# Layer 2's update, its norm and layer 3's node products in one phase, with two matrices folded into those of the gates

### Which function is being tuned?

```python
# L1: feat_in = h @ W_in.T + b_in, feat_out = h @ W_out.T + b_out
a_in = _seg_mean(feat_in[src], dst, N)
a_out = _seg_mean(feat_out[dst], src, N)
a = jnp.concatenate((a_in, a_out), axis=1)
gi = a @ w_ih.T + b_ih
gh = h @ w_hh.T + b_hh
r = jax.nn.sigmoid(i_r + h_r)
z = jax.nn.sigmoid(i_z + h_z)
n = jnp.tanh(i_n + r * h_n)
h = (1.0 - z) * n + z * h
...
x = x + h
h = jnp.maximum(_layernorm(x, axis=-1), 0.0)
# L2: means of x[src] by (dst, edge type), times rel_w (7 matrices), and by node type
out = out + m * (x @ root_w[t].T + root_b[t])      # 4 types
```

### What does the change do?

The four phases become one, `middle`, with no barrier inside. At its start W_in and W_out are each multiplied with the part of w_ih that follows them, and the biases become the rows of a matrix that one more product adds for each block, gated by whether a node has incoming or outgoing edges. Then some 70 turns (50 blocks and lags of up to 20 turns) are written out with constant addresses. In a turn each engine works on several blocks: gates of a recent one, norm by groups of ten blocks, and relation products 18 blocks behind. Transposes read the resident arrays with no staging copy, and the gates are read from PSUM. The norm uses bn_stats and bn_aggr, and one activation applies scale, shift and Relu. The relation products have one set of three banks instead of two. `rows_of` runs the parts of an engine in the order given.

```diff
-    def gru(self):
+    def middle(self):
...
+        last = lambda n: n % GN == GN - 1 or n == nb - 1
+        group = lambda n: n // GN
+        groups = -(-nb // GN)
+        LAG = GN + 5
...
+            psT = [self.ps(f"mid_pt{j}", c) for j in range(2)]
+            psG = [self.ps(f"mid_pg{j}", c) for j in range(2)]
+            psR = [self.ps(f"mid_pr{j}", c) for j in range(3)]
+            psH = self.ps("mid_ph", c)
...
+                for n_ in range(nb):
+                    hold(sp, q["rows_kept"], 2 * n_ + 2)
+                    sp.dma_start(table[n_], rows[n_ % 2][:]).then_inc(sent[n_ % 2], 16)
...
+                for k, m in enumerate((w_in, w_out)):
+                    mm(psR[k][:, 0:N3], m, wi[:, k, :], start=True, stop=True).then_inc(q["joint_ps"], 1)
+                pe.wait_ge(q["made"], 5)
+                pe.wait_ge(q["constant"], 1)
+                mm(psR[2][0:C, 0:N3], b_in[:], wi[:, 0, :], start=True, stop=False)
+                mm(psR[2][0:C, 0:N3], b_out[:], wi[:, 1, :], start=False, stop=False)
+                mm(psR[2][0:C, 0:N3], unit[:], const[0:1, 0:N3], start=False, stop=True)
+                mm(psR[2][0:C, N3:4 * D], unit[:], const[0:1, N3:4 * D], start=True, stop=True).then_inc(q["joint_ps"], 1)
+
+                def turn(i):
+                    hold(pe, q["turned"], i - 1)
+                    for k, a in enumerate((self.acc[:, i, 0:D], self.aux2[:, i, 0:D], h_of(i))):
+                        m = nc.tensor.transpose(psT[i % 2][:, k * D:(k + 1) * D], a, self.ident[:])
+                    m.then_inc(q["turned_ps"], 1)
+
+                def product(i):
+                    if i == 0:
+                        pe.wait_ge(q["joint"], 4)
+                        pe.wait_ge(q["loaded"], 16 * 5)
+                    hold(pe, q["asked"], i - 1)
+                    hold(pe, q["turned"], i + 1)
+                    o, a = psG[i % 2], turned[:, i % 2, :]
+                    mm(o[:, 0:4 * D], gate[0:C, i, :], bias[:], start=True, stop=False)
+                    mm(o[:, 0:2 * D], a[:, 2 * D:N3], wh[:, 0:2 * D], start=False, stop=False)
+                    mm(o[:, N3:4 * D], a[:, 2 * D:N3], wh[:, 2 * D:N3], start=False, stop=False)
+                    mm(o[:, 0:N3], a[:, 0:D], joint[:, 0, :], start=False, stop=False)
+                    mm(o[:, 0:N3], a[:, D:2 * D], joint[:, 1, :], start=False, stop=True).then_inc(q["product"], 1)
+
+                def turn_h(i):
+                    hold(pe, q["normed"], i + 1)
+                    hold(pe, q["h_turned"], i)
+                    nc.tensor.transpose(psH[:, 0:D], h_of(i), self.ident[:]).then_inc(q["h_turned_ps"], 1)
+
+                def product_h(i):
+                    hold(pe, q["h_turned"], i + 1)
+                    hold(pe, q["rows_kept"], 2 * i)
+                    hold(pe, q["biased"], i)
+                    for k, (a, b) in enumerate(((0, half), (half, R), (R, R + W))):
+                        m = mm(psR[k][:, 0:b - a], h_turned[:, i % 2, :], w[:, a:b], start=True, stop=True)
+                    m.then_inc(q["h_product"], 1)
+                self.rows_of(nb, LAG + 5, [(0, turn), (1, product), (LAG + 1, turn_h), (LAG + 3, product_h)])
...
+                for k in range(2):
+                    hold(act, q["joint_ps"], k + 1)
+                    a.activation(joint[:, k, :], psR[k][:, 0:N3], ACT.Copy).then_inc(q["joint"], 1)
+                hold(act, q["joint_ps"], 3)
+                a.activation(bias[:], psR[2][0:C, 0:4 * D], ACT.Copy).then_inc(q["joint"], 1)
+
+                def copy(i):
+                    hold(act, q["product"], i - 1)
+                    hold(act, q["turned_ps"], i + 1)
+                    a.activation(turned[:, i % 2, :], psT[i % 2][:, 0:N3], ACT.Copy).then_inc(q["turned"], 1)
+
+                def gates(i):
+                    hold(act, q["updated"], i - 1)
+                    hold(act, q["product"], i + 1)
+                    a.activation(rz[:, i % 2, :], psG[i % 2][:, 0:2 * D], ACT.Sigmoid).then_inc(q["gates"], 1)
+
+                def candidate(i):
+                    hold(act, q["asked"], i + 1)
+                    a.activation(n[:, i % 2, :], t[:, i % 2, :], ACT.Tanh).then_inc(q["candidate"], 1)
+
+                def root(i):
+                    if last(i):
+                        g_ = group(i)
+                        hold(act, q["variance"], g_ + 1)
+                        a.activation(rstd[:, g_ * GN:i + 1], rstd[:, g_ * GN:i + 1], ACT.Sqrt).then_inc(q["root"], 1)
+
+                def norm(i):
+                    hold(act, q["scales"], group(i) + 1)
+                    a.activation(h_of(i), x_of(i), ACT.Relu, scale=rstd[:, i:i + 1], bias=shift[:, i:i + 1])\
+                        .then_inc(q["normed"], 1)
+
+                def copy_h(i):
+                    hold(act, q["h_product"], i - 1)
+                    hold(act, q["h_turned_ps"], i + 1)
+                    a.activation(h_turned[:, i % 2, :], psH[:, 0:D], ACT.Copy).then_inc(q["h_turned"], 1)
+
+                def keep(i):
+                    hold(act, sent[i % 2], i // 2 * 16)
+                    hold(act, q["h_product"], i + 1)
+                    for k in range(2):
+                        a.activation(rows[i % 2][:, k * half:(k + 1) * half], psR[k][:, 0:half], ACT.Copy)\
+                            .then_inc(q["rows_kept"], 1)
+                self.rows_of(nb, LAG + 5, [(LAG + 4, keep), (LAG + 2, copy_h), (0, copy), (1, gates), (2, candidate),
+                                           (3, root), (LAG, norm)])
...
+                v.tensor_tensor(gate[0:C], flags_turned[:].rearrange("p (o n) -> p o n", o=1).broadcast_to([C, nb, P]),
+                                here[:].rearrange("p (b o) -> p b o", o=1).broadcast_to([C, nb, P]), ALU.mult)\
+                    .then_inc(q["joint"], 1)
...
+                def ask(i):
+                    j, o = i % 2, psG[i % 2]
+                    hold(dve, q["gates"], i + 1)
+                    hold(dve, q["updated"], i - 1)
+                    v.tensor_tensor(t[:, j, :], rz[:, j, 0:D], o[:, N3:4 * D], ALU.mult).then_inc(q["reset"], 1)
+                    hold(dve, q["reset"], i + 1)
+                    v.tensor_tensor(t[:, j, :], t[:, j, :], o[:, 2 * D:N3], ALU.add).then_inc(q["asked"], 1)
+
+                def update(i):
+                    j = i % 2
+                    hold(dve, q["candidate"], i + 1)
+                    v.tensor_tensor(t[:, j, :], h_of(i), n[:, j, :], ALU.subtract).then_inc(q["less"], 1)
+                    v.tensor_tensor(x_of(i), x_of(i), n[:, j, :], ALU.add).then_inc(q["plus"], 1)
+                    hold(dve, q["less"], i + 1)
+                    v.tensor_tensor(t[:, j, :], t[:, j, :], rz[:, j, D:2 * D], ALU.mult).then_inc(q["kept_part"], 1)
+                    hold(dve, q["kept_part"], i + 1)
+                    hold(dve, q["plus"], i + 1)
+                    v.tensor_tensor(x_of(i), x_of(i), t[:, j, :], ALU.add).then_inc(q["updated"], 1)
+
+                def moment(i):
+                    hold(dve, q["updated"], i + 1)
+                    hold(dve, q["moments"], i - 1)
+                    v.bn_stats(stats[:, i % 2, :], x_of(i)).then_inc(q["stats"], 1)
+                    hold(dve, q["stats"], i + 1)
+                    v.bn_aggr(moments[:, i, :], stats[:, i % 2, :]).then_inc(q["moments"], 1)
+                    if last(i):
+                        own_ = slice(group(i) * GN, i + 1)
+                        hold(dve, q["moments"], i + 1)
+                        v.tensor_scalar(rstd[:, own_], moments[:, own_, 1], EPS_LN, None, ALU.add)\
+                            .then_inc(q["variance"], 1)
+
+                def scale(i):
+                    if last(i):
+                        own_, k = slice(group(i) * GN, i + 1), group(i) + 1
+                        hold(dve, q["root"], k)
+                        v.reciprocal(rstd[:, own_], rstd[:, own_]).then_inc(q["inverse"], 1)
+                        hold(dve, q["inverse"], k)
+                        v.scalar_tensor_tensor(shift[:, own_], moments[:, own_, 0], -1.0, rstd[:, own_], ALU.mult,
+                                               ALU.mult).then_inc(q["scales"], 1)
+
+                def root_bias(i):
+                    hold(dve, q["h_product"], i + 1)
+                    hold(dve, types[K - 1], i - 1)
+                    v.tensor_tensor(g[:, i % 2, :], psR[2][:, 0:W], rb[:], ALU.add).then_inc(q["biased"], 1)
+
+                def root_add(i):
+                    hold(dve, q["biased"], i + 1)
+                    for k in range(K):
+                        v.scalar_tensor_tensor(x_of(i), g[:, i % 2, k * D:(k + 1) * D], own[:, k, i:i + 1], x_of(i),
+                                               ALU.mult, ALU.add).then_inc(types[k], 1)
+                        hold(dve, types[k], i + 1)
+                self.rows_of(nb, LAG + 6, [(LAG + 4, root_bias), (2, ask), (3, update), (3, moment), (4, scale),
```

(162 more changed lines are left out.)

### What did one profiled run look like?

The page is one execution under the profiler, slowest core; times in us unless marked ns, Lnnn a source line. Parts: engine busy times, 40 slices in busy tenths (PEclk is TensorE's granted clock), DMA queues, the critical chain, the costliest instruction groups (busy, mean ns, idle before and its releaser), DMA issues. The chain is left out here.

```text
span 7328.8 us, 139448 instructions
## 1 busy us (share of the span) xinstructions
PE 4974.0 (68%) x23150; PEld 4489.2 (61%) x23151; DVE 4006.0 (55%) x12484; ACT 1560.7 (21%) x3946; POOL 4765.4 (65%) x4270
## 2 busy tenths in 40 slices
PE   3999999937777764555554534688777757777665
PEld 2988888837777764444444432347777756666564
DVE  7555555565555551111111116676666667888888
ACT  3000000010000002222222213430000006666664
POOL 0776666517777768888888870017777755777774
PEclk9999999965555556656666656885555559999998
DMA  2433333316666656666666664045565535666665
GB/s 64 102 93 86 86 86 87 81 54 185 179 187 187 188 159 108 109 107 108 109 107 108 109 97 129 6 164 159 155 158 155 158 108 168 195 198 198 193 194 151
DMA packets 791771, 966.43 MB, mean 132 GB/s; under 512 B 116384, under 2 KB 475168, under 8 KB 791616
## 3 DMA queue, kind: packets, MB, share of 16 engines
q1 hardware_dynamic: 502384, 645.86, 28.9%
q0 software_dynamic: 235136, 287.46, 23.2%
q10 hardware_dynamic: 54096, 31.69, 1.6%
HBM read 722.35 MB, written 242.20 MB: 132 GB/s over the span
## 5 line engine op out<-in xcount | busy, mean ns | idle before, releaser
L1348 POOL DMA_INDIRECT t_out<-two_sums,aux x880 | 1367.9, 1554 | 301.8 <-issue 170.8
L690 POOL DMA_INDIRECT aux<-t_rel,aux x831 | 835.4, 1005 | 787.5 <-DVE aux L1208 534.6
L690 POOL DMA_INDIRECT two_sums<-t_gat,two_sums x831 | 825.3, 993 | 583.2 <-DVE h_norm L989 246.1
L718 POOL DMA_INDIRECT two_sums<-t_sent,two_sums x880 | 906.4, 1030 | 364.4 <-issue 340.0
L1390 PE MATMUL so_pe<-h_norm,aux 128*128 x1760 | 569.9, 427 | 813.6 <-DVE aux L745 813.6
L690 POOL DMA_INDIRECT aux<-t_h,aux x831 | 821.1, 988 | 437.1 <-DVE aux L1208 176.9
L1390 PEld LDWEIGHTS so_pe<-h_norm,aux 128*128 128x128 f32 x1760 | 468.4, 322 | 870.9 <-issue 870.9
L1183 PE MATMUL in_sum_p<-aux 128*128 x1760 | 687.2, 494 | 362.9 <-POOLq L689 318.7
L1183 PE MATMUL rel_sum_p<-aux 128*128 x1760 | 685.5, 494 | 132.6 <-POOLq L689 110.8
L1422 DVE COPY aux<-scatter_rows 128x4 int32 (+1 forms) x220 | 40.4, 184 | 1296.0 <-DMA t_out<-two_sums,aux 1296.0
L926 PE MATMUL ge_po<-h_norm 128*128 128x136 f32 x1760 | 703.8, 505 | 57.6 <-DVE h_norm L989 55.0
(11 more groups left out here) (289 smaller groups left out, 10526.4 us busy)
## 6 DMA issues: line engine op xcount, KB each, us to landing
two_sums<-t_relrow SPq DMA_DIRECT2D x440, 256.0 KB
two_sums<-t_srcrow SPq DMA_DIRECT2D x220, 256.0 KB
t_sel<-aux SPq DMA_DIRECT2D x220, 256.0 KB
aux<-t_relrow SPq DMA_DIRECT2D x220, 256.0 KB
aux<-t_srcrow SPq DMA_DIRECT2D x220, 256.0 KB
t_selT<-two_sums SPq DMA_DIRECT2D x220, 256.0 KB
two_sums<-t_selT SPq DMA_DIRECT2D x220, 256.0 KB
two_sums<-in_edge_t SPq DMA_DIRECT2D x880, 64.0 KB
```

The source lines that it names most:

```text
L690: nc.gpsimd.indirect_dma_start(rows[:, r % R, :], None, table, bass.IndirectOffsetOnAxis(idx[:, r:r + 1], 0))\
L718: self.nc.gpsimd.indirect_dma_start(rows[:, at.k % R, :], None, table, bass.IndirectOffsetOnAxis(idx[:, at.k:at.k + 1], 0))\
L1348: nc.gpsimd.indirect_dma_start(self.t_out[r % TABLES], bass.IndirectOffsetOnAxis(idx[:, r:r + 1], 0), sums[:, r, :], None, compute_op=ALU. ...
```

### How long did it take before?

| | |
|---|---|
| median of 3 runs | 7320.61 us (7319.26 to 7326.31) |
| profiled execution, its own time | 7330.56 us |
| its span | 7328.8 us |
| busy, share of the span | TensorE 68%, weight loads 61%, VectorE 55%, ScalarE 21%, GpSimd 65% |
| instructions recorded | 139,448 |
| DMA | 966.43 MB, mean 132 GB/s |

### What did the forecast say?

TensorE was taken to bound the merged phase: 64 + 206 + 65 = 335 us of turns, plus about 18 at the start and 5 at the end, 358 against 418. That is 60 us less: 7260 us, range 7232 to 7300.

### What happened to the run time?

Change in run time: -1.3%.

The changed kernel takes 7222.67 us (median of 3 runs, 7222.36 to 7224.2) against 7320.61: a ratio of 0.9865, 95% interval 0.9842 to 0.9887. The profiled execution took 7222.67 us, its span is 7220.9.

A forecast was written before the change was run, and what follows sets the result against it.

The forecast's parts named there:

- the sign: Whole kernel: faster by over 0.2%, chance 0.92; within 0.2%, 0.05; slower, 0.03.
- That TensorE would bound the turns: Merged phase: TensorE has 3,584 columns a block, 6.25 us; VectorE at about 5.1 us and ScalarE about 3 stay below.
- The turn with both products, 6.25 us,: Middle of the merged phase: 33 turns run gates and relation products, 6.25 us each, 206 us in all.
- The gates-only turns: Start of the merged phase: for 18 turns only gates run, 3.57 us each, 64 us in all.
- 1.75 ns a column: TensorE's price in old gates (3.33 us for 1,920 columns) and relation products (2.7 us for 1,536), transposes counted as columns.
- The ramp: End of the merged phase: 17 turns of relation products alone, about 3.8 us each, waiting for two evictions; 65 us.
- Start and end: Merged phase: about 18 us for loads, joint matrices and the low clock at the start, 5 us for the last store.
- Waits chained across four engines: Strongest way to a slower kernel: engines in written order add 1.8 us to every turn, about 7345 us; slower, 0.03.

### Why the forecast had the sign right and the size wrong

**The main cause.** The old phases left TensorE standing still or waiting: at each phase start, in the norm, and inside each block. The change makes one stream of it, in which the relation products of one block fill the time that another block's gates take in ScalarE and VectorE. The stretch from the first weight load to the first gather of layer 3 went from 418.6 to 326.6 us. TensorE's own stream shrank less: at the prices measured in the changed kernel (1.68 ns a column, 0.11 us a transpose) the old products need an estimated 50 x 6.0 = 300 us and the new 50 x 5.61 = 280 us. So about 20 of the 92 us are less work, and the other 72 are time that TensorE spent beside this stream, idle, waiting or at its low clock. These runs divide the gain (the stretch is from one profiled execution each, the whole kernel is a median):

| what | stretch | whole kernel |
|---|---|---|
| kernel before | 418.6 us | 7320.6 us |
| its three product phases written out, not looped | 400.7 us | 7298.7 us |
| and the staging copies taken out | 388.3 us | 7289.4 us |
| the new single phase, but all gates before all relation products | 391.6 us | 7279.5 us |
| the change | 326.6 us | 7222.7 us |

So in this code the interleaving carries the gain. Without it the merged phase takes about as long as the four old phases written out and freed of their copies; with it the stretch is 65 us shorter, about 5 of them a low clock that lasted longer at the start of the other execution, and the whole kernel 57 us. Writing out brought 17.8 us, taking out the copies 12.4 us.

What the merging saves by itself (node products 49 us, norm 33 us) was lost again when nothing ran beside the relation products: from the last gates to the gather they took 217 us, against 138 in the old phase with two sets of banks. Two things make them slow there. Each product waits until both evictions of the one before have emptied the only set of banks. And in the order in which TensorE's and ScalarE's parts are written, each product stands behind a transpose that waits for a copy, and that copy stands behind the same evictions. In the order as written this second wait would stay with two sets of banks; no run separates the two.

The comparison therefore doesn't show that interleaving beats every other arrangement. If the relation products of the single phase ran at the old phase's 2.48 us a block instead of 4.12, its 391.6 us would be about 310. That is an estimate, and no run tried it, but it is less than the 326.6 us of the change.

**That TensorE would bound the turns** was right. It is busy 20.00 of 20 us in turns with gates. With the bias product cut from 512 to 128 columns (the biases of two gates and a part of the third left out) a turn with both products fell from 5.61 to 4.97 us, which is 384 columns at 1.67 ns. VectorE, forecast at 5.1 us a block, was busy 3.9 us a turn there, and ScalarE 2.8 us for the forecast 3.

**The turn with both products, 6.25 us,** was the step that failed: it took 5.61 us, and 33 such turns are 21 us less than forecast. The gates-only turns took 3.13 us instead of 3.57, another 8 us. Both had been priced at 1.75 ns a column, read as phase time divided by the columns of matrices and transposes. That number held two errors. It charged a transpose like 128 matrix columns, 0.22 us, where 0.11 us pass. And it took a TensorE that was busy 18.3 and 19.3 of 20 us for one that was never kept waiting: the gates took 3.40 us a block for a stream of 2.91, with a wait of 0.67 us for the staging copy on every second block, and the relation products 2.78 us for 2.47, since VectorE's looped additions set their pace. (The forecast's 3.33 and 2.7 us, counted from records in a window, are slightly below these starts.) Taking the copies out shortened gates and norm by 13 us, and writing the loops out shortened the relation products to 2.48 us a block. The Trainium skill warns against the second reading in Trainium Kernel Development and Optimization, Performance Expectations: "matmul busy time (the `TensorMatrix` row) is a bad metric for how close a kernel is to roofline, because matmuls are pipelined"; this case agrees: in the old gates TensorE is 92% busy at 86% of the stream's rate (2.91 of 3.40 us). The change takes away the causes of both waits, so the old phases' pace was no price for the new turns.

**The ramp,** the turns at the end in which only relation products run, was right in kind and nearly in size. The forecast gave 3.8 us a turn, by the wait for the evictions alone. The last turns of the changed kernel show that wait by itself, since no transposed block is left to copy: 4800.85 - 4797.08 = 3.77 us. The turns before them took 4.12 us, since the copy of the next transposed block stands behind both evictions on ScalarE:

```profile
4789.06 0.30 PE L1581 MATMUL mid_ph<-ident,h_norm 128*128 128x128 f32 x1 [1.39 <-ACT two_sums L1629]
...
4793.18 0.30 PE L1581 MATMUL mid_ph<-ident,h_norm 128*128 128x128 f32 x1 [1.39 <-ACT two_sums L1629]
...
4797.08 2.60 PE L1588 MATMUL mid_pr<-aux,two_sums 128*128 128x448 f32 x6 [1.18 <-ACT aux L1635]
4800.85 2.60 PE L1588 MATMUL mid_pr<-aux,two_sums 128*128 128x448 f32 x6 [1.18 <-ACT aux L1635]
```

For 17 turns that is 5 us more than forecast. These turns cost 28 us over the 2.48 us that the old phase, written out, took for a block: the largest loss left in the phase.

**Start and end** were put at 23 us and took about 18: 12 us from the first load to the first transposes, 6 from the start of the last evictions to the first gather.

**Waits chained across four engines,** the way to a slower kernel, would have added 1.8 us to every turn; they added nothing measurable where gates run, as the turn of 4.97 us with the shorter bias product shows. (The 7345 us given for it are 85 us more than the forecast, which is 1.8 us for some 47 turns and not for all 68.)

By these terms the change takes 56 + 185 + 70 + 18 = 329 us for the stretch, where 358 were forecast and 326.6 measured. The medians differ by 97.9 us, 6 more than the stretch. The code outside the stretch is the same, and there the six profiled executions differ: their span less the stretch goes from 6885.0 to 6910.3 us, with the kernel before at the upper end. So the 6 us are not explained here and may be scatter.

### What carries over to other kernels?

Price TensorE's work from the starts of back-to-back instructions in one undisturbed block, each kind by itself; a phase's time divided by its columns also contains the waits that a rewrite may take away. When phases are merged, look at how each stage will run inside the new phase. In this code the merger paid only where each stage had another block's work beside it. Count also what the side-by-side arrangement costs in turns without a partner, in PSUM banks and in the written order of each engine's work: a relation block took 4.12 us there against 2.48.

### What did the runs show of the hardware?

- A float32 transpose of 128x128 is recorded with 0.27 us but holds TensorE for 0.11 us when others follow. The Trainium skill, TensorE: Matmul & The Clock Gate, Part 4: PE-mode transpose, gives about 275 ns in one kernel's context and puts most of it down to the engine's SBUF access latency. The recorded duration agrees with the figure; no run here shows what it is made of. The spacing of the starts is what a sum needs.
- VectorE's four dependent 128x128 additions took 1.83 us with addresses in loop registers and 1.50 us with constant ones, 0.08 us more for each in the loop.
- With all gates first, TensorE had only two transposes in some 5 us after 150 us without a pause. Its granted clock was then 0.50, the lower level (1.2 GHz), and one block's relation products took 4.81 us instead of 2.58.
- In the gather of layer 1's sums (2000 to 2200 us) the granted clock is 0.50 in the profile before and 1.00 in the one after, yet TensorE is busy for about the same time with about as many records:

```profile
2000.00:2200.00 200.00, 150.09 (x661) 145.13 (x661) 116.86 (x595) 0.00 (x0) 152.19 (x157) 0.50 0.68 186
```

```profile
2000.00:2200.00 200.00, 151.82 (x668) 146.83 (x668) 116.36 (x589) 0.00 (x0) 152.15 (x158) 1.00 0.69 188
```

The first is the kernel before, the second the changed one. So in this stretch the granted clock in the records says nothing of the time, and the difference between the runs' mean granted clocks (0.726 before, 0.812 after) explains none of the gain: the four other profiled executions have means from 0.620 to 0.808, and the one with 0.620 is the shortest of all six.
